# Four depthwise-separable layers on eight cores: when the 1x1 waits for its input, how a layer's first strip is shared out, and the last store in two parts

### What does this kernel compute?

```python
x: (8, 224, 224, 96) float32, NHWC
for l in range(4):
    y = relu(x)
    y = conv_general_dilated(y, dw_kernel[l], SAME, feature_group_count=96) + dw_bias[l]   # 3x3
    y = conv_general_dilated(y, pw_kernel[l], SAME) + pw_bias[l]                           # 1x1, 96 to 96
    inv = gamma[l] * rsqrt(moving_var[l] + 0.001)
    x = y * inv + (beta[l] - moving_mean[l] * inv)
return x
```

### Which lines change?

It has three parts. First, a 1x1 phase waits for z within its matmuls: the phase of output slot o waits for z of slot min(o, 1) ahead of k = 0 and for slot 2 only ahead of k = 2, where all of z was waited for before. Second, in a layer's first strip, slots 0 and 1 give VectorE three taps (the third is (0, 2)), where they gave it two; the tensor engine makes one wide matmul tap less there, and slot 2 stays as it was. Third, the very last write back is done in two ScalarE instructions of half the blocks each, and the last store of 8 rows in four stores of two rows each, two after each half.

```diff
--- before.py
+++ after.py
@@ -35,10 +35,11 @@
 
 
 CENTRE = (1, 1)
-SUMMED_FIRST = [(0, 1), (2, 1)]
+SUMMED_LEAST = [(0, 1), (2, 1)]
 SUMMED = [(0, 1), (2, 1), (0, 2)]
 SUMMED_MORE = [(0, 1), (2, 1), (0, 2), (0, 0)]
 MORE_SLOTS = (1, 2)
+LEAST_SLOT = 2
 TENSOR_TAPS = [(2, 0), (1, 0), (0, 0), (2, 2), (1, 2), (0, 2)]
 OWN = len(TENSOR_TAPS)
 TAP_ORDER = [CENTRE, (0, 1), (2, 1)] + TENSOR_TAPS
@@ -247,10 +248,19 @@
             for t in range(LAST * STRIPS, TASKS):
                 n = strip(t)
                 for g in range(GROUPS):
+                    if t == TASKS - 1 and g == GROUPS - 1:
+                        continue
                     sp.wait_ge(out_written, GROUPS * t + g + 1)
                     sp.dma_start(out[:, g, ROWS * n * PITCH:ROWS * (n + 1) * PITCH],
                                  flat_rows(g, slot_out(LAST, ROWS * n), ROWS)).then_inc(out_stored, 16)
-            sp.wait_ge(out_stored, 16 * GROUPS * STRIPS)
+
+            first, slot = ROWS * strip(TASKS - 1), slot_out(LAST, ROWS * strip(TASKS - 1))
+            for part in range(2):
+                sp.wait_ge(out_written, GROUPS * TASKS + part)
+                for row in (2 * part, 2 * part + SUBS):
+                    sp.dma_start(out[:, GROUPS - 1, (first + row) * PITCH:(first + row + 2) * PITCH],
+                                 flat_rows(GROUPS - 1, slot + row, 2)).then_inc(out_stored, 16)
+            sp.wait_ge(out_stored, 16 * (GROUPS * STRIPS + 3))
 
         @block.gpsimd
         def _(pool):
@@ -333,11 +343,11 @@
                 if ends_layer(t) and l > 0:
                     pe.wait_ge(far_copied, 16 * GROUPS * l)
                 bank_free(m)
-                first = starts_layer(t)
-                more = not first and g in MORE_SLOTS
+                least = starts_layer(t) and g == LEAST_SLOT
+                more = not starts_layer(t) and g in MORE_SLOTS
 
                 def wide(fresh):
-                    taps = ([] if more else [(1, 0)]) + [(2, 0), (2, 2)] + ([(1, 2)] if first else [])
+                    taps = ([] if more else [(1, 0)]) + [(2, 0), (2, 2)] + ([(1, 2)] if least else [])
                     for n, tap in enumerate(taps):
                         for a in (0, 2):
                             for b in range(BANDS):
@@ -345,7 +355,7 @@
                     return last
 
                 def narrow(fresh):
-                    pairs = (((1, 0) if more else (0, 0), (2, 0)), ((0, 2) if first else (1, 2), (2, 2)))
+                    pairs = (((1, 0) if more else (0, 0), (2, 0)), ((0, 2) if least else (1, 2), (2, 2)))
                     for n, (upper, lower) in enumerate(pairs):
                         for a in (0, 2):
                             for b in range(BANDS):
@@ -360,7 +370,7 @@
                     return last
 
 
-                if g == 1 and not first:
+                if g == 1 and not starts_layer(t):
                     narrow(True)
                     merges(False)
                     last = wide(False)
@@ -376,9 +386,13 @@
                 return z[part, (GROUPS * t + slot) % Z_SLOTS, HOME[slot].index((k, b)), :]
 
             def pointwise(m, t, o):
-                pe.wait_ge(z_ready, GROUPS * (t + 1))
                 bank_free(m)
                 for k in range(GROUPS):
+
+                    if k == 0:
+                        pe.wait_ge(z_ready, GROUPS * t + min(o + 1, 2))
+                    elif k == 2:
+                        pe.wait_ge(z_ready, GROUPS * (t + 1))
                     for q in range(QUADS):
                         for s in range(SUBS):
                             part = slice(s * GROUP, (s + 1) * GROUP)
@@ -452,11 +466,13 @@
                     act.wait_ge(bias_ready, 1)
                 first = slot_out(l, ROWS * n)
                 rows = img[:, o, 0:SLOTS * PITCH].rearrange("p (r w) -> p r w", w=PITCH)
-                nc.scalar.activation(
-                    rows[:, first:first + ROWS, 1:1 + W].rearrange("p (r b) w -> p b r w", b=SUBS),
-                    ps[m % 2][:, :, 0:BLK].rearrange("p b (r w) -> p b r w", w=W),
-                    ACT.Identity if l == LAST else ACT.Relu,
-                    bias=bias[:, l * GROUPS + o:l * GROUPS + o + 1]).then_inc(out_written, 1)
+                halves = (slice(0, SUBS // 2), slice(SUBS // 2, SUBS))
+                for blocks in halves if t == TASKS - 1 and o == GROUPS - 1 else (slice(0, SUBS),):
+                    nc.scalar.activation(
+                        rows[:, first:first + ROWS, 1:1 + W].rearrange("p (r b) w -> p b r w", b=SUBS)[:, blocks],
+                        ps[m % 2][:, blocks, 0:BLK].rearrange("p b (r w) -> p b r w", w=W),
+                        ACT.Identity if l == LAST else ACT.Relu,
+                        bias=bias[:, l * GROUPS + o:l * GROUPS + o + 1]).then_inc(out_written, 1)
 
             relu_input(0)
             for g in range(GROUPS):
@@ -528,7 +544,9 @@
             partial = [0]
 
             def taps_of(t, g):
-                return SUMMED_FIRST if starts_layer(t) else SUMMED_MORE if g in MORE_SLOTS else SUMMED
+                if starts_layer(t):
+                    return SUMMED_LEAST if g == LEAST_SLOT else SUMMED
+                return SUMMED_MORE if g in MORE_SLOTS else SUMMED
 
             def add(t, g, tap, first, rows, src, sem):
                 to = zv[:, (GROUPS * t + g) % ZV_SLOTS, first:first + rows, :]
@@ -572,7 +590,7 @@
             for l in range(LAYERS):
                 t0 = l * STRIPS
                 for g in range(GROUPS):
-                    for k in range(len(SUMMED_FIRST)):
+                    for k in range(len(taps_of(t0, g))):
                         sum_tap(t0, g, k)
                     if g == 0 and l == 0:
                         relu_input(1)
```

### What does the profiler show before the change?

One profiled execution on the slowest core, in us unless ns is written; L12 is line 12 of the kernel. 1 busy time (PEld: TensorE's weight loads), 2 busy tenths in 40 slices (PEclk: granted clock), 3 DMA queues, 4 the chain that ended last, 5 costly groups with the idle time before them and its releaser, 6 DMA issues.

```text
span 725.8 us, 40560 instructions; the slowest of 8 cores (719.4 to 725.8 us)
## 1 busy us (share of the span) xinstructions
PE 684.6 (94%) x19732; PEld 392.2 (54%) x19732; DVE 598.7 (82%) x327; ACT 459.2 (63%) x268; POOL 13.4 (2%) x23
## 2 busy tenths in 40 slices
PE   0889999999999999999999999999999999999995
PEld 0345545455555566555655665566654645565563
DVE  3797988899478899999748899999928979989870
ACT  1866686786376666766465676666656566576643
POOL 1000000001000000000100000000100000000000
PEclk9999999999999999999999999999999999999998
DMA  8542243220000000000000000000000123321333
GB/s 256 184 150 76 83 156 105 85 89 4 4 18 4 18 4 5 4 4 4 4 16 6 18 4 4 5 4 4 5 3 18 62 98 156 156 85 76 156 157 154
DMA packets 8513, 44.23 MB, mean 61 GB/s; under 512 B 992, under 2 KB 2848, under 8 KB 7968
## 3 DMA queue, kind: packets, MB, share of 16 engines
q1 hardware_dynamic: 8064, 40.95, 15.8%
q10 hardware_dynamic: 288, 0.70, 0.3%
HBM read 20.74 MB, written 19.35 MB: 55 GB/s over the span
## 4 chain that ended last, share of the span: by engine, by line
PE 89%; DMA 5%; ACT 3%; issue 2%; DVE 1%; SPq 0%; ACTq 0%; DVEq 0%
PE ps L309 45%; PE ps L386 31%; PE ps L318 11%; DMA img<-x_dram 5%; ACT z L442 1%; PE ps L313 1%; ACT zv L432 1%; ACT img L455 1%; DVE zv L535 1%; ACT img L423 0%; SPq L209 0%; ACTq L447 0%; ACTq L452 0%; ACTq L431 0%; DVEq L545 0%
## 5 line engine op out<-in xcount | busy, mean ns | idle before, releaser
L535 DVE SCALAR_TENSOR_TENSOR zv<-img,small,zv 128x1792 f32<-128x1792 f32 (+1 forms) x288 | 582.6, 2076 | 79.0 <-ACT zv L432 76.5
L309 PE MATMUL ps<-img,diag 32*32 32x448 f32 (+1 forms) x8688 | 380.1, 544 | 5.5 <-DVE img L523 4.2
L386 PE MATMUL ps<-z,pw_bn 32*32 32x448 f32 x8064 | 265.8, 547 | 14.2 <-ACT z L442 11.6
L309 PEld LDWEIGHTS ps<-img,diag 32*32 32x32 f32 (+1 forms) x8688 | 162.2, 114 | 192.6 <-issue 166.1
L442 ACT ACTIVATE z<-ps 128x1792 f32<-128x1792 f32 x84 | 139.8, 1664 | 175.7 <-PE ps L318 103.6
L386 PEld LDWEIGHTS ps<-z,pw_bn 32*32 32x32 f32 x8064 | 172.4, 103 | 89.9 <-issue 22.0
L455 ACT ACTIVATE img<-ps,bias 128x1792 f32<-128x1792 f32 x84 | 147.4, 1758 | 65.0 <-PE ps L386 64.8
L432 ACT ACTIVATE zv<-img,small 128x1792 f32<-128x1792 f32 x84 | 157.2, 1874 | 0.3
L318 PE MATMUL ps<-zv,small 32*32 32x448 f32 x2688 | 141.3, 543 | 2.5 <-DVE zv L535 1.7
L318 PEld LDWEIGHTS ps<-zv,small 32*32 32x32 f32 x2688 | 63.3, 103 | 28.8 <-issue 14.5
L423 ACT ACTIVATE img<-img 128x1800 f32<-128x1800 f32 (+1 forms) x14 | 24.4, 1753 | 13.5 <-DMA img<-x_dram 13.5
(11 more groups left out here) (25 smaller groups left out, 11.3 us busy)
## 6 DMA issues: line engine op xcount, KB each, us to landing
out_dram<-img SPq DMA_DIRECT2D x21, 900.0 KB, 5.3
img<-x_dram SPq DMA_DIRECT2D x18, 900.0 KB, 5.8
img<-x_dram SPq DMA_DIRECT2D x3, 1125.0 KB, 13.8
pw_bn<-pw_dram ACTq DMA_DIRECT2D x1, 576.0 KB, 14.0
halo<-img SPq DMA_DIRECT2D x3, 112.0 KB, 2.3
img<-img SPq DMA_DIRECT2D x3, 112.0 KB, 2.0
halo<-img SPq DMA_DIRECT2D x3, 84.0 KB, 3.3
img<-img SPq DMA_DIRECT2D x3, 84.0 KB, 2.1
```

What stands on the lines that cost most here:

```text
L309: return nc.tensor.matmul(to, weights, row_pair(part, l, g, row, dx), start=start, stop=stop)
L386: last = nc.tensor.matmul(ps[m % 2][q * GROUP:(q + 1) * GROUP, s, 0:BLK], pw_bn[part, layer(t), k, og * GROUP:(og + 1) * GROUP], z_of(t, k ...
L535: nc.vector.scalar_tensor_tensor(out=to, in0=src, scalar=tap_weight(layer(t), g, tap), in1=to, op0=ALU.mult, op1=ALU.add).then_inc(sem, 1)
```

### How long did it take before?

| | |
|---|---|
| time, median of 3 runs | 725.25 us (724.13 to 757.58) |
| profiled execution | 727.54 us, span of its slowest core 725.8 us |
| spans of the eight cores | 719.4 to 725.8 us |
| mean granted TensorE clock | 0.995 to 0.999 |
| busy on the slowest core | PE 684.6 us (94%), DVE 598.7 (82%), ACT 459.2 (63%) |
| chain that ended last, by engine | PE 89%, DMA 5%, ACT 3%, issue 2%, DVE 1% |
| idle time of the 1x1 matmuls that ended with ScalarE's copy to z | 11.6 us in 7 waits |
| idle time of VectorE that ended with the start of zv by ScalarE | 90.5 us in 27 waits |
| stores of the result, issue to landing | 3.6 / 5.3 / 6.5 us (least, median, most) of 21 |

### What was expected?

It took TensorE to set the time where the change acts (chain 89% PE). Terms -7.0 - 4.8 + 0.6 + 2.5 - 0.8 = -9.5 us gave 715.7 us, range 711.5 to 721.0 us, with 0.92 on within 2%.

### Did it help?

The kernel now needs 0.76% less time.

The changed kernel takes 718.69 us (median of 4 runs, 717.74 to 720.13) against 724.69 us for the one before (median of 4): the ratio is 0.9924, with a 95% interval of 0.9896 to 0.9953. In some executions the cores of one die or of both ran long at a lower granted clock; one of the kernel before (757.58 us) lifts its median from 724.13 to 724.69 us, and the ratios, and the medians of the experiments, leave such executions out. The change is worth 6.0 us by the two medians and 5.5 us by the ratio, where the prediction had 9.5 us less. The profiled execution took 717.74 us, and its slowest core has a span of 715.5 us at a mean granted clock of 0.993.

What follows compares the result with a forecast made beforehand.

Steps and rivals of the forecast that it cites:

- 1x1 waits slot by slot: At four layer ends, 1.75 us of idle TensorE during ScalarE's last copy gets covered: 7.0 us less.
- third vector tap in layers 1 to 3: First strips, two slots: TensorE saves 0.8 us per tap, 4.8 us less; 0.6 us taken back for VectorE's sums.
- third vector tap in layer 0: First strip, merge already waiting 1.66 us for VectorE: slot 0 2.1 us later, strip and strip 2's loads about 2.5 us.
- last write and store in parts: Kernel end: half the bytes after the second half write, shorter pieces, two issues, save about 0.8 us.
- z is long ready elsewhere: 1x1 phases away from the four layer ends: z is long ready, so no gain was counted there.
- the forecast expected it a little later: Layer 2 first strip: VectorE's sums a little later than elsewhere's within 0.3 us, as the tap also crosses the halo row.
- The named other side: VectorE becomes the limit in every first strip: 8 x 2.08 = 16.6 us on the path, ending at 727.7 us.

### Why was the prediction right in its direction and its range, and too high in its gain?

The forecast was 715.7 us (711.5 to 721.0) from 725.25 us, a gain of 9.5 us; measured were 718.69 us beside 724.69 us, a gain of 6.0 us (5.5 us by the ratio of 0.9924), and the kernel is 0.5 to 1.0% faster. Kernels that differ by one part each lead from one end to the other (the kernel before took 724.8 us beside them):

| step | forecast | measured |
|---|---|---|
| 1x1 waits slot by slot | -7.0 us | -8.8 us (724.8 to 716.0) |
| third vector tap in layers 1 to 3 | -4.2 us | -4.1 us (716.0 to 711.9) |
| third vector tap in layer 0 | +2.5 us | +5.8 us (711.9 to 717.7) |
| last write and store in parts | -0.8 us | +1.0 us (717.7 to 718.7) |

**The main cause of the gain is the slot by slot wait at the four layer ends.** With it alone the kernel took 716.0 us (ratio 0.9872, 0.9849 to 0.9895). In the trace TensorE stood idle for 1.75 us between the merges and the 1x1 while ScalarE copied the third slot, and afterwards the 1x1 follows at once. A steady layer went from 170.2 to 168.1 us on the median core, 2.0 us where the forecast counted 1.75. The forecast's remark that z is long ready elsewhere did not hold in layer 0: there TensorE also waited 2.6 us a core for copies of z between 46 and 185 us, and 1.6 us with the new wait, and layer 0 went from 176.9 to 172.8 us. So the waits were worth more than four times 1.75 us; the mean span of all cores fell by about 10 us, from 720.3 to 710.5 us, and the time of the slowest core by 8.8 us.

**The taps of layers 1 to 3** did what the forecast said. TensorE loses 16 matmul instructions of 50 ns (0.8 us) per slot, and VectorE, which had 2.12 us to spare behind the first strip, takes them on and works through. A layer went from 168.1 to 166.7 us. In layer 2, where the forecast expected it a little later, TensorE waited 0.23 us for it.

**The term that was mis-sized most is layer 0.** The step said: VectorE is already late there by 1.66 us, one more tap in slot 0 and one in slot 1 push the strip out by 2.5 us. The mechanism was right as far as it went, the size was not: the taps cost 5.8 us with the store whole (717.7 against 711.9) and 5.9 us with it split (718.7 against 712.8). The forecast counted only the two vector operations less the tensor work saved. The strip itself did come 1.9 us later (third slot copied 21.0 us behind the first sum; 19.1 us on the median core with two taps, where the cores lie between 17.8 and 20.1 us). What the sum left out is what a longer idle stretch does to TensorE. The wait for VectorE grew from 0 to 1.7 us to 2.6 to 4.9 us, and behind it the granted clock was 0.50 (1.2 GHz) for some microseconds on five of eight cores: on four of them the same 32 merges took 1.81 us instead of 1.05. The clock fell later in layer 0 as well. This is one core at such a place, first TensorE's timeline, then its stretches (core 1 of the changed kernel):

```profile
105.23 5.36 PE L400 MATMUL ps<-z,pw_bn 32*32 32x448 f32 x118 [2.06 <-issue]
```

```profile
102.00:104.00 2.00, 1.17 (x44) 1.00 0.35 141
104.00:106.00 2.00, 0.77 (x32) 1.00 0.00 0
106.00:108.00 2.00, 2.00 (x57) 0.57 0.03 8
108.00:110.00 2.00, 2.00 (x59) 0.58 0.00 0
110.00:112.00 2.00, 2.00 (x86) 1.00 0.04 8
```

TensorE stands still for 2.06 us with nothing that releases it, right behind a load of x, and then runs 4 us at 0.57 and 0.58: 1.7 us lost (4 us less 0.57 and 0.58 of it). Such idle time without a releaser was 4.1 us a core in the changed kernel, 3.5 us in the same kernel with the store whole, and 1.7 to 2.3 us in the kernels with two taps in layer 0. Four cores of the changed kernel had a clock fall behind the first strip, each right behind such a stall of 2.0 to 2.2 us (two more stalls of that length were not followed by one), two with the store whole, and none or one with two taps. The Trainium skill, page "TensorE: Matmul & The Clock Gate", section "Part 1: The HAM clock gate", says that "the default state is throttled, and activity releases the throttle"; the rows agree, with 0.50 behind the idle stretch and 1.00 again while TensorE is busy, though waits of 2.6, 3.4 and 3.6 us kept 1.00.

By the traces these stalls are late instructions. The instructions come by DMA too, in transfers of 16 KB on a queue of their own (154 packets and 2.52 MB in the profile of before). On the core above the trace has none between 97.5 and 102.7 us, while 900 KB of x are loaded, and one right behind it. Columns are queue, kind, packets, MB, share of 16 engines; the first line is the only one of 97.5 to 102.7 us, the second is of 102.7 to 104 us:

```profile
q1 hardware_dynamic: 134, 0.91, 50.4%
```

```profile
q8 instruction: 1, 0.02, 4.3%
```

It ended at 103.7 us, and TensorE went on at 105.2 us. In the traces of all eight kernels TensorE had 123 stalls of more than 0.4 us without a releaser between 46 and 185 us, and every one ended 1.2 to 1.6 us behind the end of such a transfer. In the 2 us ahead of these transfers the DMA engines were 82% busy (median), ahead of the others 0%. From 200 to 530 us, where x is neither loaded nor stored, there was no such stall.

That VectorE's work on the path is the smaller part was shown by filling the wait: with 48 useless matmuls in it the changed kernel took 714.4 us instead of 718.7. No clock fell in layer 0, the idle time without a releaser went from 4.1 to 2.1 us, and the strip was still 1.9 us late. So of the 5.9 us some 1.6 us (714.4 less 712.8) are VectorE's own, and 4.3 us went with the filler. With the third tap in slot 1 alone no single wait was longer than 1.6 us, the clock stayed at 1.00 in layer 0 and the kernel took 713.6 us, so it is slot 0's tap that costs, 5.1 us of the 5.9.

In the profiled executions the filler shortened layer 0 by 3.3 us on the mean core (177.9 to 174.6 us), and the trace splits that. The falls in the first strip cost 0.4 us (third slot copied at 22.0 us on three cores, 21.0 on the others), those behind it 0.9 us (1.7 us on half of the cores), and 2.1 us are the stalls for instructions. What stays open is why the stalls were fewer. The filler put 96 more matmul instructions and their weight loads ahead of all that follows, which moves the transfers of instructions against the loads of x; it also took the falls in the first strip away. These two were not separated, and two executions of the same layer 0 had 4.1 and 3.5 us of such stalls.

**The last store.** The step said: half the bytes after the last write land sooner, 0.8 us saved. It was wrong in sign. With the store whole the kernel took 1.0 us less (717.7 against 718.7), and 0.9 us less in the variant with two taps in layer 0 (711.9 against 712.8). The time from the end of the last write back to the end of the span was 4.1 us before and 5.7 us after, on the median core. The forecast took landing time to shrink with the bytes. In the traces the last store of 900 KB landed 3.6 to 4.0 us after its issue in the kernel before and 3.6 to 4.6 us in the changed one with the store whole, though the store ahead of it was still under way. The last of the four pieces of 225 KB took 4.1 to 5.7 us, and it is issued half a microsecond later, behind the issue of the third. The Trainium skill, page "DMA: Bandwidth & Descriptors", section "Anatomy of one DMA", gives a DMA a fixed cost of about 2.0 us whatever its size, beside a part that grows with the bytes (fitted there for DMAs that GpSimd issues). Here a quarter of the bytes landed no sooner than the whole, and the last piece's 4.1 to 5.7 us are over twice that fixed cost, so it alone does not explain the loss; what else holds the last piece up was not separated. The halved write back also takes 1.91 us instead of 1.76.

The named other side, VectorE's 16.6 us all on the path for 727.7 us, did not come true in layers 1 to 3; in layer 0 its two taps cost more than their 4.2 us.

### What carries over to other kernels?

A consumer that waits for everything at once should wait for each piece where it first reads it: where it follows its producer directly, that was worth 2 us at a steady layer's end here, and 8.8 us over the kernel, more than the whole change kept. Before work is moved from the busiest engine to another, look for the one stage where the busiest engine already waits for that other; there a 2.1 us operation cost 5.1 us, and leaving that stage out (712.8 us) was better than the uniform change (718.7 us). A last store is shortened by splitting only if a smaller piece lands sooner; read the landing times first. Where an engine stalls and nothing in the trace releases it, look at the DMA queue that brings its instructions.

### What did the runs show of the hardware that was not expected?

- Useless work made a kernel faster: 3.2 us of matmuls in a wait took the time from 718.7 to 714.4 us, with the granted clock at 1.00 on all cores in layer 0 instead of 0.5 behind the wait on five of eight.
- The same wait did not do the same to every core: in one execution the clock fell behind idle stretches of 2.6, 3.3, 4.4, 4.6 and 4.9 us and not behind others of 2.6, 3.4 and 3.6 us.
- TensorE ran out of instructions, by all signs, while data was loaded: all 123 stalls of over 0.4 us without a releaser, from 46 to 185 us in 64 core traces, ended 1.2 to 1.6 us behind a 16 KB transfer of instructions, and behind four of the six of 2.0 to 2.2 us in the changed kernel the granted clock fell to 0.50.
- The last store of 225 KB, of 1,800 bytes per partition, took 4.1 to 5.7 us to land over the eight cores, a single one of 900 KB 3.6 to 4.6 us; each of these DMAs took the queue 0.33 to 0.48 us to issue.
